# One dot with the reflector in place of two terms, and a new order of the step, in a Householder tridiagonalisation

### What is the reference?

```python
def _L2_gnn_ref(features, A, W1, b1, W2, b2):
    ...
    L = jnp.diag(deg) - A
    L_norm = d_inv_sqrt[:, None] * L * d_inv_sqrt[None, :]
    _, U = jnp.linalg.eigh(L_norm)
    agg = jnp.einsum('mn,bnd->bmd', U.T, features)
    h = jax.nn.relu(agg @ W1 + b1)
    out = h @ W2 + b2
    return jnp.einsum('nm,bmd->bnd', U, out)
```

### Which lines change?

With s the signed norm and e_r the unit vector, the reflector is u = x + s e_r. Before, x·z (VectorE) and z_r (ScalarE) were summed over partitions by one matmul of two columns, and m = x·z + s z_r was formed by one VectorE instruction. Now VectorE takes the dot u·z, which is m itself; the matmul sums one column, and the next column reads it straight from PSUM. x·z, which the diagonal D needs, is formed after the last step as u·z - s z_r; z_r is still computed on ScalarE, but summed by the second column of the matmul that reduced `ry` alone. `redc` and `upd[:, 2]` take a column (or two) per step instead of being read per step. The calls of the VectorE step are put in another order, now one order for each kb, and the correction matmul `grb` stands one block later in TensorE's program for kb = 1 and 2. Some waits are rewritten to fit. The core of the diff:

```diff
+                def dot_uz(r, kb, j):
                     c = slice(kb, 4)
-                    if j:
+                    if kb==3 or kb and not j:
+                        v.wait_ge(S['u'], r)
+                    elif j:
                         v.wait_ge(S['z'], pcount(r))
                     else:
                         v.wait_ge(S['zs'], r)
-                    v.tensor_tensor_reduce(sqv[:, c], XR[:, c, 0], z[:, c], 1.0, 0.0, ALU.mult, ALU.add,
+                    v.tensor_tensor_reduce(sqv[:, c], Y[:, c, r-1], z[:, c], 1.0, 0.0, ALU.mult, ALU.add,
                             rc[:, 0:1]).then_inc(S['rc'], 1)
...
-                def new_m(r):
-                    j = 2*(r-first(r//PW))
-                    v.wait_ge(S['redc'], r)
-                    v.scalar_tensor_tensor(out=m[:], in0=sn[:, 1:2], scalar=redc[:, j+1:j+2], in1=redc[:, j:j+1],
-                            op0=ALU.mult, op1=ALU.add).then_inc(S['m'], 1)
                 def next_column(r, kb):
                     c = slice(kb, 4)
-                    v.wait_ge(S['m'], r)
-                    v.scalar_tensor_tensor(out=XR[:, c, 0], in0=xgn[:, c], scalar=m[:, 0:1], in1=zn[:, c],
+                    j = r-first(r//PW)
...
+                    v.wait_ge(S['redc'], r)
+                    v.scalar_tensor_tensor(out=XR[:, c, 0], in0=xgn[:, c], scalar=redc[:, j:j+1], in1=zn[:, c],
                             op0=ALU.mult, op1=ALU.subtract).then_inc(S['x'], 1)
...
-                    a.activation(rc[:, 1:2], z[:, kb:kb+1], ACT.Copy, scale=ident[:, r%P:r%P+1]).then_inc(S['rcz'], 1)
+                    a.activation(ry[:, 1:2], z[:, kb:kb+1], ACT.Copy, scale=ident[:, r%P:r%P+1]).then_inc(S['rcz'], 1)
...
-                        if j and (kb, mb) in ((0, 1), (1, 1), (2, 2)):
+                        if j and (kb, mb) in ((0, 1), (1, 2), (2, 3)):
...
+                    t.wait_ge(S['rc'], r)
+                    t.matmul(redc[:, j:j+1], ones[:], rc[:], start=True, stop=True).then_inc(S['redc'], 1)
                     t.wait_ge(S['rcz'], r)
-                    t.wait_ge(S['rc'], r)
-                    t.matmul(redc[:, 2*j:2*j+2], ones[:], rc[:], start=True, stop=True).then_inc(S['redc'], 1)
                     t.wait_ge(S['ry'], r)
-                    t.matmul(upd[:, 2, 0:1], ones[:], ry[:], start=True, stop=True).then_inc(S['yu'], 1)
+                    t.matmul(upd[:, 2, 2*j:2*j+2], ones[:], ry[:], start=True, stop=True).then_inc(S['yu'], 1)
...
+                v.wait_ge(S['dg'], NPAN)
+                v.tensor_tensor(ZR[:, 1:511], ZR[:, 1:511], E[:, 0:510], ALU.mult).then_inc(S['zr'], 1)
+                v.wait_ge(S['zr'], 1)
+                v.tensor_tensor(D[:, 1:511], D[:, 1:511], ZR[:, 1:511], ALU.subtract).then_inc(S['zr'], 1)
```

More of the change, by code:

```diff
@@ L737, in householder @@
         red = sb('red', [P, 2])
-        rc = sb('rc', [P, 2])
-        ry = sb('ry', [P, 1])
+        rc = sb('rc', [P, 1])
+        ry = sb('ry', [P, 2])
+        ZR = sb('ZR', [P, 512])
         sig1 = sb('sig1', [P, 2])
@@ L753, in householder @@
         y = sb('y', [P, 4])
-        m = sb('m', [P, 1])
         NA = sb('NA', [P, 512, 2])
@@ L765, in householder @@
         upd = ps('upd', [P, 4, 512])
-        S = {n:PS('hh_'+n) for n in 'x xr xs alp sq red na sg sgn sigs pad rcp root sn inv gn xgn u gam ug ac row prodc c g gprod gsum prodg sumg yps zs z rc rcz redc y ry yu zn m v dg tr trc upd sub a1 rem a2 split i1 c0 d0 lnx'.split()}
+        S = {n:PS('hh_'+n) for n in 'x xr xs alp sq red na sg sgn sigs pad rcp root sn inv gn xgn u gam ug ac row prodc c g gprod gsum prodg sumg yps zs z rc rcz zr redc y ry yu zn m v dg tr trc upd sub a1 rem a2 split i1 c0 d0 lnx'.split()}
         def first(i):
@@ L782, in split_first @@
                     c = slice(kb, 4)
+                    v.wait_ge(S['x'], r)
                     v.tensor_tensor(XR[:, c, 1], XR[:, c, 0], XH[:, c, 1], ALU.subtract).then_inc(S['xr'], 1)
@@ L793, in panel_w @@
                     v.scalar_tensor_tensor(out=flatP[:, c, 2*j+1:2*j+65:63],
-                            in0=flatP[:, c, 2*j:2*j+1].broadcast_to([P, NB, 2]), scalar=upd[:, 2, 0:1],
+                            in0=flatP[:, c, 2*j:2*j+1].broadcast_to([P, NB, 2]), scalar=upd[:, 2, 2*j:2*j+1],
                             in1=y[:, c].unsqueeze(2).broadcast_to([P, NB, 2]), op0=ALU.mult,
@@ L804, in signed_norms @@
                 def signed_norms(r):
+                    v.wait_ge(S['sgn'], r)
                     v.tensor_scalar(sigs[:, 0:2], sig1[:], NA[:, r, 0:1], 1e-30, ALU.mult, ALU.add).then_inc(S['sigs'], 1)
@@ L813, in refined @@
                 def refined(r):
-                    v.wait_ge(S['rcp'], r)
+                    v.wait_ge(S['root'], r)
                     v.scalar_tensor_tensor(out=sn[:], in0=sigs[:, 0:2], scalar=rcp[:, 1:2], in1=root[:], op0=ALU.mult,
@@ L824, in vector_u @@
                     c = slice(kb, 4)
+                    v.wait_ge(S['sn'], r)
                     v.scalar_tensor_tensor(out=Y[:, c, r-1], in0=OH[:, 512-r+kb*P:512-r+3*P+1:P], scalar=sn[:, 1:2],
@@ L872, in corrected @@
                     v.tensor_tensor(z[:, c], zs[:, c], sumg[:, c], ALU.add).then_inc(S['z'], 1)
-                def dot_xz(r, kb, j):
+                def dot_uz(r, kb, j):
                     c = slice(kb, 4)
-                    if j:
+                    if kb==3 or kb and not j:
+                        v.wait_ge(S['u'], r)
+                    elif j:
                         v.wait_ge(S['z'], pcount(r))
@@ L896, in scaled_z @@
                             in1=MASK[:, 512-r+kb*P:512-r+3*P+1:P], op0=ALU.mult, op1=ALU.mult).then_inc(S['zn'], 1)
-                def new_m(r):
-                    j = 2*(r-first(r//PW))
-                    v.wait_ge(S['redc'], r)
-                    v.scalar_tensor_tensor(out=m[:], in0=sn[:, 1:2], scalar=redc[:, j+1:j+2], in1=redc[:, j:j+1],
-                            op0=ALU.mult, op1=ALU.add).then_inc(S['m'], 1)
                 def next_column(r, kb):
                     c = slice(kb, 4)
-                    v.wait_ge(S['m'], r)
-                    v.scalar_tensor_tensor(out=XR[:, c, 0], in0=xgn[:, c], scalar=m[:, 0:1], in1=zn[:, c],
+                    j = r-first(r//PW)
+                    if kb==2:
+                        v.wait_ge(S['zn'], r)
+                    elif kb:
+                        v.wait_ge(S['xgn'], r)
+                    v.wait_ge(S['redc'], r)
+                    v.scalar_tensor_tensor(out=XR[:, c, 0], in0=xgn[:, c], scalar=redc[:, j:j+1], in1=zn[:, c],
                             op0=ALU.mult, op1=ALU.subtract).then_inc(S['x'], 1)
@@ L908, in pcount, with step_0 @@
                     return r-1-r//PW
-                def step_wide(r, kb, j):
+                def step_0(r, kb, j):
                     if j:
@@ L913, in step_wide @@
                     sign(r)
+                    signed_norms(r)
                     twice_lead(r)
-                    signed_norms(r)
+                    reciprocals(r)
                     half_root(r)
-                    reciprocals(r)
                     if j:
@@ L928, in step_wide @@
                         corrected(r, kb)
-                    dot_xz(r, kb, j)
+                    scaled_x(r, kb)
                     if j:
                         prod_c(r, kb, j)
-                    scaled_x(r, kb)
+                    dot_uz(r, kb, j)
                     if j:
@@ L936, in step_wide, with step_1 @@
                     vector_y(r, kb, j)
-                    new_m(r)
                     half_yu(r, kb)
-                def step_middle(r, kb, j):
+                def step_1(r, kb, j):
                     if j:
@@ L945, in step_middle @@
                     signed_norms(r)
+                    reciprocals(r)
                     half_root(r)
-                    reciprocals(r)
                     if j:
                         prod_g(r, kb, j)
-                    matvec_sum(r, kb, j)
                     refined(r)
@@ L953, in step_middle, with step_2 @@
                         sum_g(r, kb, j)
+                    matvec_sum(r, kb, j)
                     inverses(r)
+                    vector_u(r, kb)
+                    if j:
+                        corrected(r, kb)
+                    factor(r)
+                    if j:
+                        prod_c(r, kb, j)
+                    dot_uz(r, kb, j)
+                    if j:
+                        sum_c(r, kb, j)
+                    scaled_z(r, kb)
+                    vector_y(r, kb, j)
+                    scaled_x(r, kb)
+                    half_yu(r, kb)
+                def step_2(r, kb, j):
+                    if j:
+                        gather_g(r, kb, j)
+                        sum_gather(r, j, kb)
+                    sign(r)
+                    twice_lead(r)
+                    signed_norms(r)
+                    reciprocals(r)
+                    half_root(r)
+                    matvec_sum(r, kb, j)
+                    if j:
```

(55 more changed lines are left out.)

### Where does the old version spend its time?

One profiled execution on the slowest core, in us unless ns is written; L12 is line 12 of the kernel. 1 busy time (PEld: TensorE's weight loads), 2 busy tenths in 40 slices (PEclk: granted clock), 3 DMA queues, 4 the chain that ended last, 5 costly groups with the idle time before them and its releaser, 6 DMA issues. The chain is left out here.

```text
span 4495.9 us, 79373 instructions
## 1 busy us (share of the span) xinstructions
PE 3305.7 (74%) x22490; PEld 2446.8 (54%) x22490; DVE 3518.8 (78%) x23483; ACT 1763.4 (39%) x6954; POOL 102.3 (2%) x185
## 2 busy tenths in 40 slices
PE   5787787777776666766665877877778007999998
PEld 5676776666666666666664544543435003555554
DVE  7898898898898888877778888888899993333332
ACT  2333343333333333344443545655565001444443
POOL 0000000000000000000000000000010000010010
PEclk6555555555555555555555988998889558999999
DMA  3000000000000000000000000000000000000000
GB/s 98 2 2 2 2 2 2 2 2 2 1 2 1 1 1 1 1 1 1 1 1 1 1 1 1 1 1 1 1 1 1 1 0 19 5 5 5 10 5 10
DMA packets 15184, 22.27 MB, mean 5 GB/s; under 512 B 621, under 2 KB 10394, under 8 KB 14234
## 3 DMA queue, kind: packets, MB, share of 16 engines
q1 hardware_dynamic: 14746, 17.20, 1.2%
HBM read 10.90 MB, written 6.29 MB: 4 GB/s over the span
## 5 line engine op out<-in xcount | busy, mean ns | idle before, releaser
L1161 PEld LDWEIGHTS hh_yps<-hh_XR,g_ag 128*128 128x128 bf16 x11469 | 546.7, 119 | 2.0 <-DVE g_ag L1051 2.0
L1192 PE MATMUL hh_redc<-hh_rc,g_ones 128*128 128x2 f32 x1020 | 296.3, 360 | 331.9 <-ACT hh_rc L1113 307.6
L1113 ACT ACTIVATE hh_rc<-hh_z,g_ident 128x1 f32<-128x1 f32 x510 | 151.3, 297 | 826.2 <-DVE hh_z L872 808.0
L1192 PEld LDWEIGHTS hh_redc<-hh_rc,g_ones 128*128 128x128 f32 x1020 | 255.3, 311 | 397.3 <-ACT hh_rc L1113 397.3
L1161 PE MATMUL hh_yps<-hh_XR,g_ag 128*128 128x3 bf16 x11469 | 438.2, 167 | 1.9 <-DVE g_ag L1051 1.9
L1194 PE MATMUL hh_upd<-hh_ry,g_ones 128*128 128x1 f32 x1020 | 299.1, 362 | 175.0 <-DVE hh_ry L891 167.7
L1194 PEld LDWEIGHTS hh_upd<-hh_ry,g_ones 128*128 128x128 f32 x1020 | 255.5, 311 | 218.8 <-DVE hh_ry L891 215.9
L1157 PE MATMUL hh_redb<-hh_red,g_ones 128*128 128x2 f32 x1022 | 285.2, 349 | 82.7 <-ACT hh_sqa L1099 76.5
L616 PE MATMUL p_gate<-p_hs,g_wihT 128*128 128x256 f32 (+2 forms) x624 | 319.7, 620 | 16.2 <-DVE p_hh L473 9.1
L1157 PEld LDWEIGHTS hh_redb<-hh_red,g_ones 128*128 128x128 f32 x1022 | 256.2, 311 | 123.7 <-issue 53.4
L1616 DVE TENSOR_TENSOR g_YT<-ew_C,ew_PR 128x56 f32<-128x56 f32 x1280 | 276.9, 216 | 41.8 <-issue 0.2
(11 more groups left out here) (471 smaller groups left out, 8359.4 us busy)
## 6 DMA issues: line engine op xcount, KB each, us to landing
out_dram<-p_ob SPq DMA_DIRECT2D x16, 256.0 KB, 2.3
g_V<-in_adj_dram SPq DMA_DIRECT2D x1, 1024.0 KB, 5.1
lstm_weights<-g_wihT SPq DMA_DIRECT2D x1, 1024.0 KB, 3.9
lstm_weights<-g_whhT SPq DMA_DIRECT2D x1, 1024.0 KB, 6.0
g_wihT<-lstm_weights SPq DMA_DIRECT2D x1, 1024.0 KB, 4.8
g_whhT<-lstm_weights SPq DMA_DIRECT2D x1, 1024.0 KB, 6.9
g_w<-in_L_gnn_W_dram SPq DMA_DIRECT2D x1, 512.0 KB
su_w<-in_L_gnn_W_dram SPq DMA_DIRECT2D x2, 128.0 KB
```

The costliest lines, as they stand in the source:

```text
L1113: a.activation(rc[:, 1:2], z[:, kb:kb+1], ACT.Copy, scale=ident[:, r%P:r%P+1]).then_inc(S['rcz'], 1)
L1161: mm = t.matmul(yps[:, 3*mb:3*mb+3], Ab[:, k, nb, mb*P:(mb+1)*P], XH[:, nb, 1::2], start=(nb==kb and k==0), stop=(nb==3 and k==2))
L1192: t.matmul(redc[:, 2*j:2*j+2], ones[:], rc[:], start=True, stop=True).then_inc(S['redc'], 1)
```

### How long did it take before?

| what | before |
|---|---|
| median of 3 runs | 4494.8 us |
| the profiled execution, its time / its span | 4497.6 us / 4495.9 us |
| VectorE busy | 3518.8 us (78%), 23483 instructions |
| TensorE matmul busy | 3305.7 us (74%), 22490 instructions |
| ScalarE busy | 1763.4 us (39%), 6954 instructions |
| Householder steps: first and last next-column write | 60.9 us, 2437.1 us |
| reduction behind m (`redc`, two matmul passes a step): idle ahead of it | 331.9 us |
| reduction behind the panel vector (`upd[:, 2]`): idle ahead of it | 175.0 us |
| next column to next column, one step: kb = 1, late in a panel | 4.91 us (1329.97 to 1334.88) |
| the same, kb = 2, early in a panel | 4.09 us (1802.32 to 1806.41) |
| the same, kb = 3, middle of a panel | 3.87 us (2253.57 to 2257.44) |

### What was predicted before the run?

It took the serial time between next-column writes in 510 Householder steps as the bound. Gains of 28 + 32 + 13 + 20 = 93 us, with about 1 us for the diagonal, gave 4402 us, 8 in 10 between 4362 and 4438.

### What happened to the run time?

The edit saved 1.1% of the run time.

The changed kernel takes 4446.52 us (median of 4 runs, 4445.73 to 4449.45) against 4496.53 us for the kernel before; the ratio is 0.9891, 95% interval 0.9876 to 0.9907. That is 50 us faster, where 93 us were forecast, and outside the range of 4362 to 4438 us. The profiled execution's span is 4445.4 us.

A forecast was written before the change was run, and what follows sets the result against it.

The forecast's parts named there:

- a bare dependence: Two blocks: the column trails m by 0.26 us; removing m gives 0.25 us for 128 steps, the moved dot eating some.
- ScalarE's product off the path: Widest stage: the reduction no longer waits for ScalarE's half of its operand; up to about 0.13 us more gained.
- by about 0.1: Widest stage: the dot must now follow the reflector and moves back by about 0.1, leaving 0.3 us for short panels.
- an estimate between these: One-block stage: 0.16 us, taken between 0.25 us for two blocks and 0.1 us for three; 20 us in the sum.
- the way to the other side: Every stage: dependent dot and later correction matmul outweigh m's slot by 0.1 us in 510 steps, 4545 us; slower 0.04.
- m's issue slot: Four blocks, where wide panel products fill VectorE: only m's slot is gained; 0.22 us on the mean of 127 steps.
- The correction matmul: Three blocks: the norm correction's matmul moves behind another matrix-vector block and may give part back; 0.1 us for 128 steps.
- one step late in a panel: Three blocks: next instruction follows m 0.13 us later, VectorE is full; 0.1 us for 128 steps, 13 us in all.

The follow-up runs named there:

- the one with three edits: Changed kernel with scaled z behind y (four blocks), root ahead of reciprocals (two), dot taking x ahead of the reflector (one); 4436.38 us against 4485.81 before, a single time.

### Why was the prediction right in direction and wrong in size?

4402 us were forecast and 4446.5 were measured: a gain of 50 us for 93. The main cause of the measured gain is the removed link. The scalar m stood between the reduction over partitions and the next column; with m put back as a copy, and all else of the change kept, the kernel took 4534.4 us, 1.0107 of the kernel before, where the change is at 0.9891: 2.16%, 97 us. The gain ends at 50 us because the rest of the change costs 49 us without it, and the largest shown cost of its kind is the dot's new place. With the dot moved behind the reflector for two blocks and one block, in the kernel before and nothing else, that kernel took 55 us longer (4551.1 against 4496.1 us), 0.30 us a step for one block and 0.08 for two.

- Right: the direction, and that the column trailed m by a bare dependence of 0.26 us. With m back, reduction to column is 0.30 us in every stage; without it 0.09 to 0.12. On the mean this part of the step lost 0.25, 0.19, 0.19 and 0.21 us for four, three, two and one block. ScalarE's product off the path also came as forecast: the reduction starts 0.05 us after the dot in place of 0.15 to 0.18.
- Wrong, the step that failed: the prediction had the dot move back "by about 0.1", had that eat only "some" of 0.25 us for two blocks, and gave the one-block stage 0.16 us as "an estimate between these". In the traces the dot ends 0.35 us later in the step for one block (2.806 to 3.157 us), 0.15 for two (3.214 to 3.361), 0.06 for three (3.541 to 3.603) and 0.29 for four (3.815 to 4.101). So the reduction, in place of an earlier start, starts 0.23, 0.05 and 0.16 us later for one, two and four blocks, and only for three 0.06 earlier. For one block the old order had run the dot well ahead of the reflector, and the later start costs more than the removed link gives: the step went from 3.881 to 3.908 us, -4 us where +20 were forecast. For four blocks it is not the reflector, which is ready at 3.38 us of the step, but the new order, which puts the dot behind two more instructions (the scaled x and the products for c). The prediction had named a net loss of 0.1 us in every stage as the way to the other side; a net loss came for one block alone, 0.03 us a step.
- Wrong in size, four blocks: 7 us for 28. Early in a panel the step fell by 0.23 us, late in it not at all (5.428 to 5.421). The forecast gave m's issue slot there, 0.13 us. In the trace the step's second dot, which takes y and follows m, waited for y until 0.27 us after y's start, with m inside that wait; with m gone it starts 0.26 us after y's start. A slot inside a wait freed nothing. Moving the scaled z into the wait left the step at 5.417 us, as the column then waited for it and y came no sooner. Late in a panel this dot's reduction (the panel vector's) and the panel write behind it set the pace: with only the order of that reduction's two waits turned, the step fell to 5.351.
- Wrong in size, two blocks: 14 us for 32. Besides the dot, the new order put the root behind the reciprocals; putting it back ahead, in one run with edits to other stages, brought the step from 4.110 to 4.014 us, some 12 us over the stage. The correction matmul that stands one block later, which the prediction let give part back, was not run alone; for two blocks its result is there 0.22 us before VectorE reads it.
- Wrong in size to the other side, three blocks: 30 us for 13. The forecast read one step late in a panel, where VectorE was full; early in a panel the kernel waited for the reduction there too, and the step fell by 0.31 us. Late it fell by 0.19: in the trace the scaled x, which stood ahead of y, now stands in the wait that m had filled, and y starts 0.20 us earlier in the step.
- Not foreseen: a second wait. The trace holds it as an instruction of its own ahead of its consumer (on TensorE's sequencer 51 ns long, on VectorE's 21 ns). With two pairs of waits written in the other order, and no other edit, the panel vector's reduction started 0.054 us after its operand instead of 0.146, the column for one block 0.051 instead of 0.111 after the reduction, and the ratio was 0.9868 for 0.9891. The Trainium skill's page "Advanced Engine Details and Errata", section "Sequencer Loop", has the engine's instructions wait for semaphores themselves and control instructions start in the sequencer's microcode. That section gives no time for either; in these traces a consumer whose last wait is an instruction of its own starts 0.06 us (VectorE) to 0.09 us (TensorE) later.

The Trainium skill's page "VectorE: DVE Perf Modes", section "Rules for kernel authors", advises for chained operations to minimize their count, not the semaphores. The count alone does not foretell the time here: with VectorE's count unchanged, moving one dot cost 55 us, and the order of two waits alone moved a column by 0.06 us.

By stages, the forecast missed by 24 us for one block, 18 for two and 21 for four, and by 17 the other way for three. For one block the miss is the dot's new place, as the run with the dot moved in the old order shows; in the new order it was not isolated, because taking the dot ahead again (with x in place of the reflector) let the reduction end 0.19 us earlier and left the step at 3.907 us, set by VectorE's own order. For two blocks 12 us are the place of the root, by a single execution. For four blocks some 5 us came back with the order of waits (0.04 us a step), and 4 us lie in the ends of its three panels (18.10 us each before, 19.44 after, by the clock as told below); the other 12 or so, the later dot among them, are argued from the trace and stay open.

### What carries over to other kernels?

In a serial recurrence, price a removed instruction by the link that it stood in, from producer's end to consumer's start (0.30 us against 0.04 to 0.12 here), and then look for what the rewritten operand must now wait for: read where that operand stood in the old order, stage by stage, before sizing it. An instruction that sat inside another's wait was free to keep and brought nothing when it went, unless another could be moved into its place. Where a consumer has two waits, see in the trace which ends last, and let that one ride on the instruction.

### What did the runs show of the hardware that was not expected?

The end of a panel took 18.1 or 20.1 us for the same matmuls, by TensorE's granted clock. The view by stretches, of the panel ends at steps 32, 64, 96 and 224 (length, busy time of each engine, granted clock, DMA); the kernel before:

```profile
208.02:226.12 18.10, 11.85 (x78) 7.81 (x78) 10.60 (x37) 7.74 (x21) 0.00 (x0) 0.59 0.00 0
...
1198.27:1211.95 13.68, 7.47 (x51) 5.69 (x51) 7.50 (x34) 5.29 (x17) 0.00 (x0) 0.62 0.01 2
sum 68.00, PE 43.03 PEld 29.11 DVE 39.29 ACT 28.57 POOL 0.00; mean PE 10.76 PEld 7.28 DVE 9.82 ACT 7.14 POOL 0.00
```

The changed kernel:

```profile
203.43:223.56 20.13, 13.92 (x79) 8.68 (x79) 10.58 (x36) 7.68 (x22) 0.00 (x0) 0.50 0.00 0
373.20:391.26 18.06, 11.85 (x79) 7.89 (x79) 10.58 (x36) 7.68 (x22) 0.00 (x0) 0.59 0.00 0
...
sum 73.50, PE 49.26 PEld 31.85 DVE 39.17 ACT 28.55 POOL 0.00; mean PE 12.31 PEld 7.96 DVE 9.79 ACT 7.14 POOL 0.00
```

At 0.50 the engine runs at the lower of its two levels, 1.2 GHz, throughout; at 0.59 part of the stretch is at 2.4 GHz. In the change three of these four panel ends miss the rise, and the four are 5.5 us longer together. Ahead of them TensorE did the same short f32 reductions and matrix-vector products as before, at 0.50. Both lengths occur within the changed kernel; the three panel ends with four blocks took 18.1 to 18.3 us in the kernel with m put back and 20.0 us each in the one with three edits. No run here says what decides; the 5.5 us are part of its profiled execution.
